# Three f32r products in place of one f32 product in a two-layer mixer: the front's decay, k, r and values

### What does this kernel compute?

```python
xn = (x - mu) / jnp.sqrt(var + EPS) * ln_g + ln_b          # z below
w = jax.nn.sigmoid(xn @ Wx @ Ww + bw)                      # decay = 1 - w
k = (xn @ Wk);  v = (xn @ Wv);  r = jax.nn.sigmoid(xn @ Wr)
state = (1.0 - wt)[..., None] * state + kt[..., None] * vt[..., None, :]
out = jnp.einsum('bhd,bhde->bhe', rt, state)               # then @ Wo
...
x = x + s * g        # g: silu of a mixture of 8 experts, 2 of them picked per token
xn = _layernorm(x)   # xn1 below, which the second layer starts from
...
```

### What was edited?

z is evicted twice from PSUM, once to f32r (`znT_hi`, ScalarE) and once to f32; GpSimd subtracts the two for `znT_lo`. The weights are split in the same way once, on VectorE, before the first turn. From the second front on, decay, k, r and the values are three f32r products each (high by high, low by high, high by low). The first front stays whole. ScalarE evicts z before xn; rd moves into the tile of `ysum`, and `bkv_hi`, `bkv_lo` into those of `znT_hi`, `znT_lo`.

```diff
+        rd = [ysum[g][:].rearrange("p j n -> p (j n)") for g in range(LANES)]
...
+            def three(i, g, name):
+                writable(pe, i, g, name)
+                o = at(name, g)[:]
+                mm(o, z_hi[name][:], znT_hi[g][:], start=True, stop=False)
+                mm(o, z_lo[name][:], znT_hi[g][:], start=False, stop=False)
+                fills(mm(o, z_hi[name][:], znT_lo[g][:], start=False, stop=True), g, name)
+
             def front_products(i):
+                for g in both:
+                    ready(pe, i - 1, g, "znT_hi")
+                    ready(pe, i - 1, g, "znT_lo")
+                    three(i, g, "decay")
+                    three(i, g, "k")
+                for g in both:
+                    three(i, g, "r")
+                for g in both:
+                    route(i, g)
+
+            def front_values(i):
+                for g in both:
+                    for m, name in enumerate(("vw_lo", "vw_hi")):
+                        writable(pe, i, g, name)
+                        for n in range(2):
+                            o = at(name, g)[:, n * NH * P:(n + 1) * NH * P]
+                            tokens = slice((2 * m + n) * P, (2 * m + n + 1) * P)
+                            mm(o, znT_hi[g][:, tokens], vo_hi[:], start=True, stop=False)
+                            mm(o, znT_hi[g][:, tokens], vo_lo[:], start=False, stop=False)
+                            last = mm(o, znT_lo[g][:, tokens], vo_hi[:], start=False, stop=True)
+                        fills(last, g, name)
...
-            def front_first(i):
+            def front_first(i, split=True):
+                for g in both:
+                    full(act, i, g, "znT")
+                    if split:
+                        af(znT_hi[g][:], at("znT", g)[:], ACT.Identity, bias=WT["ln_b"][:], scale=WT["ln_g"][:]
+                           ).then_inc(done["znT_hi"][g], 1)
+                    drain(i, g, "znT", znT[g][:], ACT.Identity, bias=WT["ln_b"][:], scale=WT["ln_g"][:])
                 for g in both:
                     drain(i, g, "xnT", xnT[g][:], ACT.Copy)
-                    drain(i, g, "znT", znT[g][:], ACT.Identity, bias=WT["ln_b"][:], scale=WT["ln_g"][:])
...
+            def front_zn_lo(i):
+                for g in both:
+                    ready(pool, i - 1, g, "znT_hi")
+                    drained(pool, i, g, "znT")
+                    tt(znT_lo[g][:], znT[g][:], znT_hi[g][:].bitcast(F32), ALU.subtract
+                       ).then_inc(done["znT_lo"][g], 1)
...
             def turn(i, last_out=True, more=True):
                 main(i, last_out)
+                front_zn_lo(i + 1)
                 tail_gate(i)
                 front_rk(i + 1)
                 front_r(i + 1)
```

More of the change, by code:

```diff
@@ L124, in build @@
         ones = sb("ones", [P, P], F32R)
-        bkv_hi = sb("bkv_hi", [P, 2 * P], F32R)
-        bkv_lo = sb("bkv_lo", [P, 2 * P], F32R)
         bkv_two = sb("bkv_two", [P, 2 * P], F32R)
@@ L133, in build @@
         w_decay = sb("w_decay", [P, P])
+        z_hi = {n: sb(f"{n}_hi", [P, P], F32R) for n in ("decay", "k", "r")}
+        z_lo = {n: sb(f"{n}_lo", [P, P], F32R) for n in ("decay", "k", "r")}
+        vo_hi = sb("vo_hi", [P, NH * P], F32R)
+        vo_lo = sb("vo_lo", [P, NH * P], F32R)
         w_vo = sb("w_vo", [P, NH * P])
@@ L158, in build @@
         rF = lanes("rF", [P, NH, G])
-        rd = lanes("rd", [P, G])
         rk = lanes("rk", [P, G])
@@ L184, in build @@
         znT = act_sq
+        znT_hi = lanes("znT_hi", [P, G], F32R)
+        znT_lo = lanes("znT_lo", [P, G], F32R)
+        bkv_hi, bkv_lo = znT_hi[0][:, 0:2 * P], znT_lo[0][:, 0:2 * P]
         sig0 = lanes("sig0", [P, TILES, P])
@@ L220, in build @@
         bkv_split = sem("bkv_split")
+        z_split = sem("z_split")
         w1_loaded = sem("w1_loaded")
@@ L236, in build @@
                  "rstd1", "rstd2", "s2", "sig0", "sig1", "tot_level", "x1", "xk", "xn", "xnT_hi", "xnT_lo",
-                 "xn1T", "xn1", "xr", "zn"]
+                 "znT_hi", "znT_lo", "xn1T", "xn1", "xr", "zn"]
         done = {n: sems(n + "_done") for n in names}
@@ L495, in front_turned, with front_whole @@
                     transposes(i, g, "znT", zn[g])
-            def front_products(i):
+            def three(i, g, name):
[4 more added lines that the diff above has]
+                fills(mm(o, z_hi[name][:], znT_lo[g][:], start=False, stop=True), g, name)
+            def front_products(i):
+                for g in both:
[18 more added lines that the diff above has]
+                        fills(last, g, name)
+            def front_whole(i):
                 for g in both:
@@ L505, in front_products @@
                     route(i, g)
-            def front_values(i):
                 for g in both:
@@ L580, in _ @@
             pe.wait_ge(prep_done, 4)
-            front_products(0)
-            front_values(0)
+            front_whole(0)
             for g in both:
@@ L588, in _ @@
             pe.wait_ge(bkv_split, 5)
+            pe.wait_ge(z_split, 8)
             def turn(i):
@@ L764, in _ @@
             act.wait_ge(pool_set, 1)
-            front_first(0)
+            front_first(0, split=False)
             front_hi(0)
@@ L1093, in _ @@
             start_grow(0)
+            whole = {"decay": w_decay, "k": WT["Wk0"], "r": WT["Wr0"]}
+            for n in whole:
+                nc.vector.tensor_copy(z_hi[n][:], whole[n][:]).then_inc(z_split, 1)
+            nc.vector.tensor_copy(vo_hi[:], w_vo[:]).then_inc(z_split, 1)
+            dve.wait_ge(z_split, 4)
+            for n in whole:
+                tt(z_lo[n][:], whole[n][:], z_hi[n][:].bitcast(F32), ALU.subtract).then_inc(z_split, 1)
+            tt(vo_lo[:], w_vo[:], vo_hi[:].bitcast(F32), ALU.subtract).then_inc(z_split, 1)
             def turn(i, last_out=True, more=True):
```

### What did one profiled run look like?

How to read it: one execution, slowest core, us unless ns; L and a number is a source line. 1 busy time by engine, 2 the same in 40 slices (tenths; PEclk the granted TensorE clock), 3 DMA queues, 4 the chain that set the end, 5 groups by cost and what they waited for, 6 DMA issues and landing times. The chain is left out here.

```text
span 683.1 us, 13540 instructions
## 1 busy us (share of the span) xinstructions
PE 624.9 (91%) x4198; PEld 545.0 (80%) x4198; DVE 556.1 (81%) x1516; ACT 376.8 (55%) x774; POOL 347.8 (51%) x383
## 2 busy tenths in 40 slices
PE   3829999999999999999999999999999999999690
PEld 2628988899788988889788997889788997889670
DVE  3469659997989878997899979898889978698836
ACT  5606458367564466456583557555673675624361
POOL 4563325853566525844457536754448535465205
PEclk9959999999999999999999999999999999999895
DMA  7034111430243120440323211440313301331101
GB/s 231 7 105 122 56 32 26 133 93 17 77 126 86 37 83 14 133 109 0 92 88 99 61 47 46 125 114 9 92 45 110 93 15 47 125 89 37 32 1 31
DMA packets 47452, 49.22 MB, mean 72 GB/s; under 512 B 5952, under 2 KB 30528, under 8 KB 47296
## 3 DMA queue, kind: packets, MB, share of 16 engines
q1 hardware_dynamic: 47424, 48.89, 25.1%
HBM read 44.42 MB, written 4.46 MB: 72 GB/s over the span
## 5 line engine op out<-in xcount | busy, mean ns | idle before, releaser
L632 ACT ACTIVATE act_sq<-u 128x512 f32<-128x512 f32 x128 | 77.0, 626 | 165.7 <-DVE u L870 128.8
L1179 POOL TENSOR_TENSOR kF<-kF,tot 128x256 f32<-128x256 f32 x96 | 82.6, 872 | 108.3 <-PE bank_c L422 107.6
L422 PE MATMUL bank_c<-rF,kF 128*128 128x128 f32 x896 | 113.5, 280 | 16.5 <-POOL kF L1179 12.0
L445 PEld LDWEIGHTS bank_y<-late,act_sq 128*128 128x128 f32 x1024 | 124.2, 192 | 5.5
L445 PE MATMUL bank_y<-late,act_sq 128*128 128x128 f32 x1024 | 124.6, 275 | 0.0
L422 PEld LDWEIGHTS bank_c<-rF,kF 128*128 128x128 f32 x896 | 107.1, 194 | 19.2 <-issue 19.1
L870 DVE SCALAR_TENSOR_TENSOR u<-bank_h,cw_b 128x512 f32<-128x512 f32 x128 | 83.6, 683 | 20.6 <-PE bank_h L438 19.3
L861 DVE TENSOR_TENSOR rF<-rF,tot 128x512 f32<-128x512 f32 x96 | 74.2, 795 | 10.4 <-PE bank_c L422 9.9
L847 DVE COPY_PREDICATED a_diag<-late,bank_c 128x512 f32<-128x512 uint32 x80 | 71.2, 962 | 0.0
L1150 POOL TENSOR_TENSOR rs<-ve,minus_half 128x4 f32<-128x4 f32 x32 | 32.6, 1019 | 58.4 <-DVE ve L829 58.1
L436 PE MATMUL bank_h<-xnT_hi,w_hi 128*128 128x512 f32 x128 | 57.7, 451 | 0.7
(11 more groups left out here) (152 smaller groups left out, 1398.6 us busy)
## 6 DMA issues: line engine op xcount, KB each, us to landing
cw_b<-cw_rows SPq DMA_DIRECT2D x128, 256.0 KB, 4.2
x_in<-x SPq DMA_DIRECT2D x16, 256.0 KB, 3.1
x_res<-x SPq DMA_DIRECT2D x16, 256.0 KB, 3.0
out<-o_out SPq DMA_DIRECT2D x16, 256.0 KB, 2.3
late<-in_late SPq DMA_DIRECT2D x1, 1192.0 KB, 8.7
cw_rows<-rootT SPq DMA_DIRECT2D x64, 4.0 KB, 1.4
vw<-in_w SPq DMA_DIRECT2D x1, 512.0 KB, 6.7
early<-in_early SPq DMA_DIRECT2D x1, 456.0 KB, 6.0
```

What stands on the lines that cost most here:

```text
L422: last = mm(ps[:, j * P:(j + 1) * P], kF[g][:, j * P:(j + 1) * P], q, start=True, stop=True)
L445: last = mm(at("moe", g)[:, j * P:(j + 1) * P], act_sq[g][:, j * P:(j + 1) * P], w2[:, e, :], start=(e == 0 and j == 0), stop=(e == E - 1) ...
L632: af(act_sq[g][:], u[g][:], ACT.Square).then_inc(done["act_sq"][g], 1)
L1179: tt(left, left, pairs(g, l)[:, :, 1:2].to_broadcast([P, G // (2 * half), half]), ALU.mult).then_inc(done["kF_level"][g], 1)
```

### What were the times without the change?

| | |
|---|---|
| median of three runs | 687.59 us (686.57 to 688.86) |
| profiled execution, its span | 684.94 us, 683.1 us |
| TensorE busy, granted clock | 624.9 us (91%), 0.967 |
| VectorE, ScalarE, GpSimd busy | 556.1 us (81%), 376.8 us (55%), 347.8 us (51%) |
| TensorE waits for xn1 of VectorE (line 833) | 8.5 us, 8 times, the longest 5.5 us |
| TensorE waits for kF of GpSimd (line 1179), at the start | 12.0 us, once |
| a tile of xn1 on VectorE, minimum / median / maximum | 337 / 342 / 1329 ns |
| rk of one lane on GpSimd, mean | 1269 ns |

### What did the forecast say?

TensorE, busy for 91% of the span, was taken to bound the kernel. A loss of 1.35 us per hand-over, 9.5 us over seven, plus up to 1 us for the weight splits, led to 697.5 us, range 684 to 704.

### What happened to the run time?

The edit cost 3.6% of the run time.

The changed kernel takes 711.3 us (709.97 to 712.49, six runs) against 686.62 us for the kernel before (six runs): 1.0363 of it, with an interval of 1.0345 to 1.0381. The direction was forecast, the size was not: 24.7 us more, where about 10 were predicted and 704 us was the upper end of the range. The profiled execution took 710.49 us, its span is 708.6 us, 25.5 us longer than before.

The account below looks back on a forecast made before the run.

Parts of the forecast that it names:

- f32r products cost less than f32 ones: Decay, k and r on TensorE: three f32r products for one f32 save about 0.14 us; six fall from 5.15 to some 4.3.
- The two parts of z come in time from ScalarE and GpSimd: Before decay: two more ScalarE evictions (0.77 us each) fit its idleness; GpSimd's subtractions end near 330.9, before TensorE needs them.
- The second lane's tiles are each held by a GpSimd operation: VectorE's xn1: rk follows rs at once, all four tiles are held, ending at 341.0 instead of 339.05, 1.95 us more.
- The values, in f32r, give back 0.6 us per hand-over: Values on TensorE: 16 passes (3.44 us) become 24 of about 0.12 us, an estimate; 0.6 us less.
- The sum: Per hand-over: 1.95 us more for xn1, less 0.6 for the values, gives 1.35 us; over seven hand-overs 9.5 us.
- The start costs up to 1 us: Start of the kernel: the eight weight splits fall largely into TensorE's 12 us wait and add up to 1 us.

### Why the direction was right and the size wrong

The main cause of the slowdown is that GpSimd's products r x k and r x decay, rk and rd, come to run beside VectorE's normalisation of the second lane. Since the f32r products deliver r earlier, rk starts the moment that GpSimd has made the second lane's rs (the factor 1/sqrt of the variance), and rd follows it. VectorE's tiles are then held one by one, TensorE runs dry waiting for them, and its clock falls for the work behind. With rk, and so rd behind it, made to wait for the normalisation, and nothing else altered, the changed kernel took 669.8 us instead of 711.3. The same edit brought the kernel before from 686.8 to 679.1 us. So the collision cost 7.7 us before and costs 41.5 us now, 33.8 us more; the f32r products by themselves save 9.3 us; the difference is, as it must be by its construction, the measured loss of 24.5 us against the 686.8 us of those runs.

Point by point:

- **f32r products cost less than f32 ones: held.** Six products of decay, k and r were to fall from 5.15 to some 4.3 us per hand-over; they took 4.27 us. The time saved there was lost in the wait, as forecast.
- **The two parts of z come in time from ScalarE and GpSimd: held for TensorE, and incomplete.** ScalarE still stood idle for 2.64 us ahead of decay, and TensorE didn't wait for the parts of z. But in the last hand-over the subtraction on GpSimd held VectorE's sum x + x_res, 1.73 us instead of 0.69, and the wait there was 4.29 us instead of 3.35.
- **The second lane's tiles are each held by a GpSimd operation: borne out, nearly to the number.** 1.95 us more was forecast for the normalisation; eight tiles took 6.22 us instead of 4.32, 1.90 us more. The Trainium skill, page SBUF — State Buffer, section "Who interferes with whom", says that a VectorE operation in a two-port mode and a GpSimd one exclude each other for a whole instruction; the trace, which does not show the mode, agrees on the blocking, with tiles of 0.34 us that take up to 1.33 us.
- **The values, in f32r, give back 0.6 us per hand-over: this step failed.** The sum priced them at the full clock, 0.12 us a product. Behind 3.35 us of idleness the granted clock was 0.50, 1.2 GHz, and they ran at 0.21 us. From the start of the last transposes to the end of the values a hand-over took 5.84 us, against 3.95 us before: 1.89 us lost in place of 0.6 gained. With the wait filled by 14 products that nothing reads, the clock stayed at 1.00, the same stretch took 3.34 us and the kernel 695.8 us. So the low clock costs the changed kernel 15.5 us, about 2.2 us in each of seven hand-overs. The kernel before had it in sight: in two of its seven hand-overs the values ran at the lower clock behind a wait of 0.48 us, 1.7 us longer each time. The rest, some 12 us, is new, and that is the term the sum lacked. The Trainium skill, page TensorE: Matmul & The Clock Gate, section "What's actually happening", describes a gate that passes fewer pulses unless activity opens it; this trace agrees, with 1.00 ahead of the wait and 0.50 behind it.
- **The start costs up to 1 us: too low.** The first turn ended 2.0 us later (its transposes of z for the next turn began at 90.5 us instead of 88.5). TensorE had its kF at 50.16 us instead of 48.21. Most of that stood already in the first front, whose rk began 1.59 us later: 0.33 us came before its first transposes, and with z evicted ahead of xn the first products waited 1.51 us for ScalarE's evictions instead of 0.80. GpSimd's products up to kF, beside the splits of the weights, then took 3.18 us instead of 2.81. No run takes the start apart.

In the fourth hand-over the account closes: 1.91 us until the last transposes start, and 1.89 us behind, are 3.80 us, 81.78 instead of 77.98 us from one turn's transposes of z to the next. The forecast had 1.95 and -0.6, 1.35 in all. Over all seven hand-overs the stretch behind took 39.9 us instead of 31.0: 8.9 us lost where 4.2 were to be gained. Of the 25.5 us that the span grew, that and the 2.0 us of the start leave 14.6 for what lies ahead, where 13.7 were forecast. So the miss lies in the values, 13.1 us, and hardly in the wait.

### What carries over to other kernels?

When a change makes an input ready earlier, ask which off-path engine will start on it, and whose work it will run into: here one wait that holds GpSimd's products back until VectorE's tiles are done made the kernel 41.5 us faster. Where a wait of TensorE grows, price what follows it at the lower clock as well, since the idle time may be only half of the bill. Even a wait of 0.47 us brought the lower clock in some hand-overs, which makes a saving behind it unreliable.

### What did the runs show of the hardware?

GpSimd operations that follow each other without a gap let only one tile of VectorE through at each boundary: four tiles of 0.34 us then need four GpSimd operations of 1.25 us. A VectorE sum with both inputs in SBUF is held as well: with the values alone in f32r it took 1.72 us instead of 0.69 beside GpSimd's subtractions in the last hand-over, while the product ahead of it, which reads one input from PSUM, took its 0.69 us beside the same subtractions. In the changed kernel's fourth hand-over the sum began just ahead of the second subtraction: it took 0.69 us, and GpSimd's two subtractions 3.01 us instead of 2.50.

The clock fell behind waits as short as 0.47 us, but not behind each: with the values alone in f32r it fell in four of the five hand-overs with that wait, and the times of that kernel spread from 686.09 to 691.84 us. What decides between them isn't settled by these runs.
